# Dense steps of TensorE ahead of the wide update in the odd chunks of a gated delta-rule kernel

### Which function is being tuned?

```python
# per batch element: 16 heads of 64, a recurrence over 2048 tokens
def step(S, inp):
    k_t, q_t, v_t, beta_t, a_t = inp
    S = S * a_t[..., None, None]
    kv_mem = jnp.einsum('bhd,bhde->bhe', k_t, S)
    delta = (v_t - kv_mem) * beta_t
    S = S + k_t[..., :, None] * delta[..., None, :]
    y_t = jnp.einsum('bhd,bhde->bhe', q_t, S)
    return (S, y_t)
...
ctx = _rmsnorm(ys, norm_w) * jax.nn.silu(gate)
attn = ctx.reshape(b, l, D_OUT) @ Wo.T + bo
# q, k (normalised), v, gate, beta, alpha come from dense products of layernorm(x)
x = x + _layernorm(attn)
x = x + _layernorm(ffn(_layernorm(x)))   # ffn: x and weight rounded to a 6-bit grid in blocks of 32
```

### What does the change do?

In `spread`, the third pause's work, `post(q, slot, 2)`, is issued ahead of the wait for `rd` and the wide `take_off`, no longer behind them. For even chunks and the last ones nothing changes, since there `rest` does not exist. The work itself, its amount and the other engines' programs are the same. Among the slots with an odd chunk, part 2 holds work in slot 3 (`queried`, two head pairs), 5 (two dense products), 9 (one dense product and `queried`) and 13 (two dense products and the bias); slots 1 and 11 have an empty part 2.

```diff
             post(q, slot, 1)
+            post(q, slot, 2)
             if c in (1, 3, 5):
 
                 e.wait_ge(*at("rd", (w, c + 1)))
                 take_off(w, c, c + 2, NC).then_inc(*tick("rest", (w, c)))
-            post(q, slot, 2)
```

### What did one profiled run look like?

One profiled execution on the slowest core, in us unless ns is written; L12 is line 12 of the kernel. 1 busy time (PEld: TensorE's weight loads), 2 busy tenths in 40 slices (PEclk: granted clock), 3 DMA queues, 4 the chain that ended last, 5 costly groups with the idle time before them and its releaser, 6 DMA issues.

```text
span 1562.9 us, 32966 instructions; the slowest of 8 cores (1547.4 to 1562.9 us)
## 1 busy us (share of the span) xinstructions
PE 1146.0 (73%) x9982; PEld 619.3 (40%) x10096; DVE 939.9 (60%) x2404; ACT 837.5 (54%) x2307; POOL 992.8 (64%) x882
## 2 busy tenths in 40 slices
PE   0468888788889715778787787877878778778752
PEld 0234444444444413345344444444444444444420
DVE  1335776777565303546767767767776776776752
ACT  0146656655666604445656565665665666556632
POOL 6103435544423354856988888898898898889522
PEclk9879999999999955575878788797787898878876
DMA  9945434543534397957566757658567675765000
GB/s 153 173 94 179 149 135 158 172 131 118 183 115 151 132 208 168 189 122 156 120 146 155 166 127 183 146 151 174 139 155 169 147 168 133 179 148 114 29 27 27
DMA packets 184692, 222.34 MB, mean 142 GB/s; under 512 B 86819, under 2 KB 107587, under 8 KB 184522
## 3 DMA queue, kind: packets, MB, share of 16 engines
q1 hardware_dynamic: 176570, 207.61, 52.4%
q0 software_dynamic: 7952, 12.62, 5.3%
HBM read 168.49 MB, written 63.96 MB: 149 GB/s over the span
## 4 chain that ended last, share of the span: by engine, by line
PE 42%; DVE 17%; issue 15%; POOL 13%; ACT 5%; DMA 4%; SPq 2%; another core or an unknown queue 1%; POOLq 0%; DVEq 0%; ACTq 0%
PE bank L743 12%; PE bank L925 6%; PE bank L1006 5%; DMA w_v<-Wv 3%; PE bank L948 3%; PE bank L915 3%; POOL ya L692 2%; POOL ya L690 2%; DVE p_ L1578 2%; DVE p_ L1568 2%; PE bank L904 2%; PE bank L978 2%; PE bank L769 2%; DVE p_ L1572 2%; DVE bank L1574 1%
## 5 line engine op out<-in xcount | busy, mean ns | idle before, releaser
L925 PE MATMUL bank<-bd,utc 64*64 64x64 f32 (+3 forms) x1280 | 158.7, 330 | 80.7 <-ACT utc L1219 56.7
L1243 ACT ACTIVATE bd<-ad,hm 128x96 f32<-128x96 f32 (+1 forms) x512 | 183.4, 418 | 39.1 <-DMA sqk<-qm_ 39.1
L1568 DVE TENSOR_TENSOR p_<-tx_,bank 128x128 f32<-128x128 f32 x256 | 72.2, 282 | 218.2 <-PE bank L925 158.4
L569 POOL TENSOR_TENSOR kd_<-kh_,gneg_ 128x1024 f32<-128x1024 bf16 x16 | 30.4, 1902 | 248.4 <-PE bank L769 193.1
L1219 ACT COPY utc<-bank 64x128 f32<-64x128 f32 x224 | 57.9, 258 | 204.9 <-PE bank L915 204.9
L915 PE MATMUL bank<-idf,u_ 128*64 128x128 f32 x224 | 75.7, 338 | 116.6 <-DVE u_ L1581 77.9
L668 POOL TENSOR_TENSOR pd<-are,tx_ 128x512 f32<-128x512 f32 (+2 forms) x96 | 155.5, 1619 | 0.0
L925 PEld LDWEIGHTS bank<-bd,utc 128*64 128x64 f32 (+1 forms) x1280 | 86.0, 168 | 173.7 <-issue 171.7
L948 PE MATMUL bank<-wo_,idb 128*128 128x512 bf16 x297 | 121.8, 474 | 1.7 <-issue 1.7
L674 POOL TENSOR_TENSOR tx_<-tx_,pd 128x256 f32<-128x256 f32 x96 | 104.1, 1084 | 13.8
L1229 ACT COPY u_<-bank 128x32 f32<-128x32 f32 x224 | 41.8, 187 | 108.9 <-DVE p_ L1578 102.5
(11 more groups left out here) (196 smaller groups left out, 3089.0 us busy)
## 6 DMA issues: line engine op xcount, KB each, us to landing
are<-sdc SPq DMA_DIRECT2D x64, 1024.0 KB, 13.7
x_<-x SPq DMA_DIRECT2D x16, 512.0 KB, 6.3
sk<-k_ SPq DMA_DIRECT2D x16, 512.0 KB, 6.3
skt<-kt_ SPq DMA_DIRECT2D x16, 512.0 KB, 2.9
sqt<-qt_ SPq DMA_DIRECT2D x16, 512.0 KB, 3.6
sa<-am_ SPq DMA_DIRECT2D x16, 512.0 KB, 4.2
sqk<-qm_ SPq DMA_DIRECT2D x16, 512.0 KB, 5.3
lkt<-skt SPq DMA_DIRECT2D x32, 256.0 KB, 15.0
```

The costliest lines, as they stand in the source:

```text
L925: mm = e.matmul(r[h2 * 64:(h2 + 1) * 64, :, lo * 8:hi * 8], s_utc[0:k1, u0 + h2 * 64:u0 + (h2 + 1) * 64], bd[:, h2, :, (lo - 1) * 8:(hi - ...
L1243: block = e.activation(out=bd[:, :, hp], in_=ad, func=AF.Copy, scale=s_hm[:, hp:hp + 1])
L1568: first = e.tensor_tensor(p1, sq4(t3, 0), row4(r3[:, :, 0:4]), ALU.mult)
```

### How long did it take before?

| | |
|---|---|
| time, median of 3 runs | 1572.82 us (1570.2 to 1638.78) |
| profiled execution, its own time | 1564.45 us |
| span of its slowest core (core 2) | 1562.9 us |
| spans of the 8 cores | 1547.4 to 1562.9 us |
| busy: TensorE (PE) / VectorE (DVE) / ScalarE (ACT) / GpSimd (POOL) | 73% / 60% / 54% / 64% |
| granted TensorE clock, mean of a core | 0.836 to 0.844 |

### Faster or slower?

The edit saved 0.55% of the run time.

The kernel with the change takes 1563.45 us (median of 5 runs, 1563.17 to 1587.2) against 1573.03 us before; the ratio is 0.9945, with a 95% interval from 0.9928 to 0.9962: a gain of some 8.7 us, well within 2%. The ratio compares the four fast runs of each kernel and leaves out one slow run of each (1638.78 and 1587.2 us). The size of the gain is less sure than this interval says: those four runs of before lie at 1570.2 to 1574.12 us, while in the two later series the same kernel took 1567.0 and 1566.8 us on average (30 and 20 runs).

A forecast was written before the change was run, and what follows sets the result against it. A recurrence loop over TensorE, ScalarE and VectorE bounds the changed part. About 0.6 us for each of some 14 full pairs, 8 us at most, much swallowed, leaves some 3 us less: 1569 us, range 1556 to 1582.

The forecast's parts named there:

- idle time of TensorE in slots 9 and 13: In front of the wide update; moved work would fill it, winning at most 0.25 us in each of the two slots.
- one that was put at nothing: Slot 3, where the forecast expected the swap to win nothing.
- the work up to the turn to be the same: On TensorE, the swap leaves this work unchanged, so only idle time in front of the wide update can be gained.
- idle time of about 0.25 us in front of the update: Slot 13: TensorE stands empty about 0.25 us before the wide update; the moved dense products would fill it.
- such a loss: Behind the turn: long work of VectorE and GpSimd swallows much of the at most 8 us, leaving some 3 us.
- The granted clock: More of each pair at the lower level: 1.5 us lost in each of 16 pairs, near 1597 us; chance of slower 0.03.

### Why was the prediction right in time and wrong in its reason?

The forecast was 1569 us, within 2% of before, with some 3 us gained, from idle time of TensorE in slots 9 and 13. The kernel with the change took 1563.45 us (ratio 0.9945, 95% interval 0.9928 to 0.9962): direction, class and range held, the gain was 8.7 us. That the time lies in the range is in part luck: the slots that were to pay showed no gain, and one that was put at nothing did.

**The main cause.** In slot 3 the change lets TensorE do the two halves of `queried`, small products in 64x64 tiles, in one block, where the 128-row wide update used to stand between them. Two blocks of eight took 0.62 us each at the lower clock, one block of sixteen takes 1.05 us, and slot 3 fell from 3.85 to 3.66 us. With this slot changed alone the kernel took 1559.65 us against 1566.76, ratio 0.9945 (0.9924 to 0.9966), as much as the whole change gained. With the update left behind all of `queried` but a filler product put between the halves, slot 3 of the first pair went back to 3.87 us and the gain was gone (0.9990, 0.9971 to 1.0009).

**The step that failed: the forecast took the work up to the turn to be the same, so that only idle time in front of the wide update could be gained, and with it put slot 3 at nothing.** The list of products is the same, its duration is not: here it depends on into how many blocks the small products are cut. The two blocks of eight stood in the trace of before; a block of sixteen stood in slot 10 of the first pair of the same trace, at the same lower clock, and would have shown the price, 1.04 us from its start to the next:

```profile
632.61 1.12 PE L904 MATMUL bank<-s_,lqt 64*64 64x64 f32 x16
633.65 0.42 PE L915 MATMUL bank<-idf,u_ 128*64 128x128 f32 x1
```

**The terms that were right locally brought nothing measurable.** In slot 13 the idle time of about 0.25 us in front of the update was real: where the granted clock was above 0.9 the slot fell from 2.94 to 2.77 us with slots 5 and 13 changed alone, but the kernel took 1.0005 of the time before (0.9983 to 1.0028). Slot 9 fell from 3.04 to 2.93 us with that slot changed alone, and the kernel took 0.9994 (0.9975 to 1.0013), while slot 10 grew by 0.07 us. The forecast had expected such a loss, from the long work of VectorE and GpSimd behind the turn. VectorE does wait for GpSimd's rounding in slots 9 and 10, but that wait did not grow, so what took the gain back is not shown.

**The size.** Slot 3 gives 16 x 0.19 = 3 us directly. With slot 3 changed alone the mean of the 8 cores fell by 5.6 us over the repeated runs (1555.7 to 1550.1, standard error 0.6), and the slowest core, which sets the time, by 8.4 us (1565.4 to 1557.1 on average), since the cores also lay closer together. Where these further 2.6 and 2.7 us come from is open. The one profile of that kernel is too coarse to find the place: its second stage is 4.0 us shorter than before, 2.3 us of it in the first three pairs, with a standard error of 1.1 us. Nor is it sure that the whole change gained as much as slot 3 alone: in its four runs the mean core took 1552.4 us, 3.3 us less than before in the later series.

**The clock.** The granted clock, which the forecast had only as a risk, did rise with slot 3 changed alone: the mean over a core's whole run was 0.842 in these runs and 0.838 before, and in slots 4 and 5 it was 0.66 and 0.59 in place of 0.52 and 0.51, with 6.54 us for the two slots in place of 6.74. But the traces do not show that this lift shortens a pair. In the kernel after, 48 of 96 full pairs (the 4th to the 15th of each core) had the lift; from slot 4 to slot 4 of the next pair they took 56.5 us, those without it 56.0 us. Slots 4 to 6 were 1.1 us shorter in them, and slots 10 to 13 were 1.4 us longer, slot 10 alone by 0.7 us. With slot 3 changed alone it was the same: 56.5 us with the lift, 56.1 us without. So the lift in slots 4 and 5 as the source of the further gain is not shown.

**A shorter slot is not the same as a higher clock.** With slot 3's filler product left out, slot 3 fell by 0.43 us in the first pair and by 0.36 us on average, but slots 4 and 5 stayed at 0.50, and slot 6, from its turn to the first product of the window's close, grew from 3.23 to 3.42 us; the kernel took 0.9977 (0.9953 to 1.0001). The mean core fell by 4.3 us, less than the 16 x 0.36 = 5.8 us that slot 3 saved, while the joined block brought it 5.6 us for 3 us saved. What in the order of TensorE's work brings the upper clock sooner was not isolated.

### What carries over to other kernels?

When steps of TensorE are swapped, compare the sequence of tile shapes before and after, not only waits and sums: small-tile products that are cut by a full-height one pay a fixed part twice, here about 0.2 us for each extra block at the lower clock. Look for a longer block of the same kind in the trace and take its duration against that of two short ones. A saving at one place is worth what the next wait leaves of it, so change the places one at a time: here the change of one slot gained as much as the whole change, and two slots that really got shorter gave nothing that the runs could show. And follow a gain that goes with the clock through the whole loop: here what slots 4 to 6 won at the higher clock was lost again in slots 10 to 13.

### What did the hardware show that was not expected?

A block of 64x64 products has a fixed part. From start to the next start eight took 0.62 us and sixteen 1.05 us, both at the lower clock, so eight more cost 0.43 us, and 0.19 us are left that are paid once for each block. Next to an update in 64x64 tiles no such pause is seen; the timeline of TensorE in the kernel after, behind slot 3 of the first pair:

```profile
610.71 0.37 PE L925 MATMUL bank<-bd,utc 64*64 64x64 f32 x2 [0.44 <-ACT utc L1219]
610.73 0.36 PE L904 MATMUL bank<-s_,lqt 64*64 64x64 f32 x1
610.84 0.34 PE L925 MATMUL bank<-bd,utc 64*64 64x64 f32 x2
```

There a `queried` product starts 0.02 us behind an update of the same tile shape and in the midst of its products, while a 128-row product behind a block of eight starts 0.62 us after the start of the block, of which 0.43 us are the eight products by this count. The Trainium skill, "TensorEngine Tiling (Array Packing)", Key Properties, says that changing the tiling mode, not just the tile, drains TensorE. The trace agrees in kind, with 0.19 us for each block; no run here separates the draining from other fixed costs of a block.

The granted clock answered to the order of work inside one slot: with the same products and the filler ahead of one joined block, slots 4 and 5 had 0.66 and 0.59 on average; with the filler between the halves 0.54 and 0.53; without the filler 0.50 and 0.50. It was above 0.6 over the two slots in 45, 12 and 0 of 104 cases (13 pairs of 8 cores), before in 5. These are the two levels (2.4 and 1.2 GHz) mixed over pairs and cores.
